# Layer 3's attention vectors as stationary operands, the value bias as columns, the output elu from PSUM, 14 warm-up transposes, and new orders of steps

## The diff under test

- The products of layer 3's weights with its vectors no longer have the 128x128 weight blocks stationary and 2 columns moving. GpSimd copies the vectors into zeroed blocks of 32 columns (`AR`), these are the stationary operands, and the weights move in 256 columns, into four 32-row strips of one PSUM bank. ScalarE copies that bank out, TensorE turns it in 4 transposes, and ScalarE copies the columns into W3 and W4.
- Layer 1's value bias is loaded as columns (`BV`), not as a block of equal rows that TensorE transposes.
- The vectors are loaded ahead of the turned weights, under a semaphore of their own.
- The output's elu: VectorE writes min(scale·x, 0) and scale·x straight from PSUM, ScalarE does the exponential alone.
- Warm-up transposes before the first real work: 14, not 36.
- The tables of the order of steps are replaced on TensorE, ScalarE, GpSimd and VectorE.

```diff
     "sp":
         "9g0 16g1 8b0 8b1 1e0 1d0 1d1 1e1",
     "pe":
-        "2a0 1w0 3a0 2a1 1a0 1a1 2a0 1a1 1a0 1a1 1a0 1w0 2a1 1w0 3a1 2g0 1w0 2g0 1y0 1g0 3y0 2w0 1g1 1g0 1g1 3w0 1g0 "
...
+        "2a0 1w0 2a0 1a1 1a0 2a1 5a0 2a1 3w0 2g0 1w0 2a1 2g0 1w0 2a1 1g0 2y0 1g0 1a1 1y0 1g0 2p0 1g0 2p0 1y0 2p0 2g1 "
...
     "act":
-        "2a0 1w0 6a0 1a1 1a0 1a1 6a0 2a1 1a0 12a1 3g0 1y0 4g0 3y0 2g0 1w0 1g0 1g1 1w0 3g0 1p0 1g0 1p0 1g1 1g0 2p0 2g0 "
...
+        "2a0 1w0 2a0 1a1 3a0 1a1 9a0 8a1 2w0 1g0 3a1 1g0 1a1 1g0 1a1 1w0 1a1 4g0 1y0 4g0 2y0 2g0 1p0 2g0 3p0 3g0 1y0 "
...
     "pool":
-        "1a0 1g0 1a1 1g1 4h0 1h1 1f0 1u0 3h1 1f1 1d0 1e0 1d0 2e0 1d1 1d0 1u1 1e1 1d1 1e1 1d1 1e1",
+        "1w0 1a0 1a1 1g0 1g1 4h0 1h1 1f0 2h1 1u0 1h1 1f1 1d0 3e0 1u1 1d1 2d0 1e1 1d1 1e1 1d1 1e1",
     "dve":
-        "5a0 4a1 1a0 1a1 8g0 1a1 3g1 5g0 3g1 2g0 1g1 1y0 6g0 1g1 6g0 1g1 5g0 1w0 6g0 1h0 5g0 1w0 2g0 1h0 6g0 1y1 6g0 "
...
+        "6a0 3g0 2a1 5g0 3a1 13g0 1w0 1a1 2g1 3g0 1g1 6g0 3g1 2g0 1y0 1g1 3g0 1h0 10g0 1g1 10g0 1h0 2g0 1g1 1h0 8g1 "
...
 }
...
-WARM_UP = 36
+WARM_UP = 14
 RING_BANKS = {"s": 4, "x": 2, "b": 2}
...
         elif stage == "rest":
             yield [("products", 0, 0)]
-            yield from (2 * K - 1) * [[]]
+            yield [("rows", 0, 0)]
+            yield []
             yield [("products", 0, 1)]
-            yield from (2 * K - 1) * [[]]
         elif stage == "bias":
-            yield [("columns", 0, 0)]
             yield [("sum", 0, 0)]
         elif (part, stage) == ("c", "wh"):
             yield [(stage, h, t) for t in range(EARLY_TILES[b])]
...
         W4 = sb("W4", [P, H3 * K, D + 2])
         FF1, FF2 = sb("FF1", [P, K, D]), sb("FF2", [P, K, D])
         A0, A2, A3, A4 = sb("A0", [P, 2]), sb("A2", [P, K, 2]), sb("A3", [P, K, H3, 2]), sb("A4", [P, K, 2])
+        AR, BV = sb("AR", [P, K, H3 + 1, Q]), sb("BV", [P, K])
         BQK, B1 = sb("BQK", [P, 2, K]), sb("B1", [P, K])
         BO, B2, GAMMA, BETA = (sb(n, [P, D]) for n in ("BO", "B2", "GAMMA", "BETA"))
...
         exc = [x.rearrange("p k n -> p (k n)") for x in xtg]
-        bv_rows, bv_columns = ex[:, 0:D], ex[:, D:2 * D]
+        product_rows = ex[:, 0:2 * D]
         Z = {p: sb(f"Z{p}", [P, T, N]) for p in "gb"}
...
         s_early = sem("first_weights_loaded")
+        s_vectors = sem("attention_vectors_loaded")
+        s_spread = sem("attention_vectors_spread")
         s_turned = sem("turned_weights_loaded")
         s_qkv = sem("query_key_value_weights_loaded")
         s_w = sem("weights_loaded")
...
             for b in range(1, B):
                 sp.dma_start(xb[:, b], x[b]).then_inc(x_loaded[b], 16)
-            for dst, name in ((A2, "a2"), (A3, "a3"), (A4, "a4"), (hts[:, 0:T * N], "w3t"),
-                              (whf_flat[:, 2 * P:2 * P + K * D], "w2t"), (whb_flat[:, 0:T * N], "w4t")):
+            for dst, name in ((A3, "a3"), (A4, "a4"), (A2, "a2")):
+                load(dst, name, s_vectors)
+            for dst, name in ((hts[:, 0:T * N], "w3t"), (whf_flat[:, 2 * P:2 * P + K * D], "w2t"), (whb_flat[:, 0:T * N], "w4t")):
                 load(dst, name, s_turned)
             for dst, name in ((BQK, "bqk"), (WQ, "wq"), (WK, "wk"), (WV, "wv")):
                 load(dst, name, s_qkv)
             def late_loads():
-                for dst, name in ((bv_rows, "bv"), (WO, "wo"), (BO, "bo"), (W2, "w2"), (W3, "w3"), (W4, "w4"), (FF1, "f1"),
+                sp.dma_start(BV[:, :], w["bv"][0:1, :].rearrange("o (k p) -> (o p) k", k=K), allow_slow_non_contiguous=True).then_inc(s_w, 16)
+                for dst, name in ((WO, "wo"), (BO, "bo"), (W2, "w2"), (W3, "w3"), (W4, "w4"), (FF1, "f1"),
                                   (B1, "b1"), (FF2, "f2"), (B2, "b2"), (GAMMA, "gamma"), (BETA, "beta")):
                     load(dst, name, s_w)
...
             def attention_weights():
+                pe.wait_ge(s_vectors, 16 * N_VECTORS)
                 pe.wait_ge(s_turned, 16 * N_TURNED)
                 job = jobs["w", 0, "products", 0, 0]
                 free(job)
                 for k in range(K):
                     for o in range(K):
-                        pe.matmul(job.bank[:, 2 * k:2 * k + 2], w2t[:, o, k * P:(k + 1) * P], A2[:, o, :],
+                        last = pe.matmul(job.bank[:, 2 * k:2 * k + 2], w2t[:, o, k * P:(k + 1) * P], A2[:, o, :],
                                   start=o == 0, stop=o == K - 1)
-                for k in range(K):
+                last.then_inc(job.full, 1)
+                yield
+                pe.wait_ge(s_spread, 1)
+                job = jobs["w", 0, "rows", 0, 0]
+                free(job)
+                for o in range(K):
                     for h in range(H3):
-                        c = 2 * K + 8 * k + 2 * h
-                        for o in range(K):
-                            last = pe.matmul(job.bank[:, c:c + 2], w3t[:, h, o, k * P:(k + 1) * P], A3[:, o, h, :],
-                                             start=o == 0, stop=o == K - 1)
-                        if h % 2 == 1:
-                            if (k, h) == (K - 1, H3 - 1):
-                                last.then_inc(job.full, 1)
-                            yield
+                        pe.matmul(job.bank[Q * h:Q * (h + 1), 0:D], AR[:, o, h, :], w3t[:, h, o, :],
+                                  start=o == 0, stop=o == K - 1)
+                yield
+                for o in range(K):
+                    for a in range(G4):
+                        last = pe.matmul(job.bank[Q * a:Q * (a + 1), D:2 * D], AR[:, o, H3, :], w4t[:, o, a * D:(a + 1) * D],
+                                         start=o == 0, stop=o == K - 1)
+                last.then_inc(job.full, 1)
+                yield
+                drained(job)
                 job = jobs["w", 0, "products", 0, 1]
                 free(job)
-                for k in range(H3 * K):
-                    for o in range(K):
-                        last = pe.matmul(job.bank[:, 2 * k:2 * k + 2], w4t[:, o, k * P:(k + 1) * P], A4[:, o, :],
-                                         start=o == 0, stop=o == K - 1)
-                    if k % 2 == 1:
-                        if k == H3 * K - 1:
-                            last.then_inc(job.full, 1)
-                        yield
+                for k in range(2 * K):
+                    last = pe.transpose(job.bank[:, k * P:(k + 1) * P], product_rows[:, k * P:(k + 1) * P], ident[:, :])
+                last.then_inc(job.full, 1)
+                yield
             def value_bias():
                 pe.wait_ge(s_w, 16 * N_LOADS)
-                job = jobs["w", 0, "columns", 0, 0]
-                free(job)
-                for k in range(K):
-                    last = pe.transpose(job.bank[:, k * P:(k + 1) * P], bv_rows[:, k * P:(k + 1) * P], ident[:, :])
-                last.then_inc(job.full, 1)
-                yield
-                drained(job)
                 job = jobs["w", 0, "sum", 0, 0]
                 free(job)
                 for k in range(K):
-                    last = pe.matmul(job.bank[:, 0:D], bv_columns[:, k * P:(k + 1) * P], WO[:, k, :],
+                    last = pe.matmul(job.bank[:, 0:D], BV[:, k:k + 1].broadcast_to([P, P]), WO[:, k, :],
                                      start=k == 0, stop=k == K - 1)
                 last.then_inc(job.full, 1)
                 yield
...
                 job = jobs["w", 0, "products", 0, 0]
                 act.wait_ge(job.full, job.count)
-                act.activation(W2[:, :, D:], job.bank[:, 0:2 * K].rearrange("p (k c) -> p k c", k=K), ACT.Copy)
-                act.activation(W3[:, :, :, D:], job.bank[:, 2 * K:2 * K + 2 * H3 * K]
-                               .rearrange("p (k h c) -> p k h c", k=K, h=H3), ACT.Copy).then_inc(job.drained, 1)
-                yield
+                act.activation(W2[:, :, D:], job.bank[:, 0:2 * K].rearrange("p (k c) -> p k c", k=K),
+                               ACT.Copy).then_inc(job.drained, 1)
+                yield
+                job = jobs["w", 0, "rows", 0, 0]
+                yield from evacuate(job, product_rows, job.bank[:, :])
                 job = jobs["w", 0, "products", 0, 1]
-                yield from evacuate(job, W4[:, :, D:], job.bank[:, 0:2 * H3 * K].rearrange("p (k c) -> p k c", k=H3 * K))
+                act.wait_ge(job.full, job.count)
+                act.activation(W3[:, :, :, D:], job.bank[:, 0:D].rearrange("p (k h c) -> p k h c", k=K, h=H3)[:, :, :, 0:2],
+                               ACT.Copy)
+                act.activation(W4[:, :, D:].rearrange("p (a k) c -> p k a c", a=G4),
+                               job.bank[:, D:2 * D].rearrange("p (k a c) -> p k a c", k=K, a=G4)[:, :, :, 0:2],
+                               ACT.Copy).then_inc(job.drained, 1)
+                yield
             def evacuate(job, dst, src):
...
                     act.wait_ge(*elu_done["b"].at(b, h))
                 else:
-                    read = jobs["w", 0, "sum", 0, 0]
```

(80 more changed lines are left out.)

## The program it belongs to

```python
def _gat_heads(x, adj, W, a):
    Wh = jnp.einsum('bnf,hfo->bhno', x, W)
    f1 = jnp.einsum('bhno,ho->bhn', Wh, a[:, :O])
    f2 = jnp.einsum('bhno,ho->bhn', Wh, a[:, O:])
    e = f1[:, :, :, None] + f2[:, :, None, :]
    ...
    attn = jax.nn.softmax(e, axis=-1)
    return jnp.einsum('bhnm,bhmo->bhno', attn, Wh)
h = jax.nn.elu(_gat_heads(enc_inputs, adj, W_heads, a_heads))
h = jnp.transpose(h, (0, 2, 1, 3)).reshape(B, N, -1)
out = _gat_heads(h, adj, W_out[None], a_out[None])[:, 0]
out = jax.nn.elu(out)
ffn = jnp.maximum(out @ w1 + b1, 0.0) @ w2 + b2
y = ffn + out
...
return (y - mu) / jnp.sqrt(var + LN_EPS) * ln_gamma + ln_beta
```

## The kernel as it stood

| | before |
|---|---|
| time, median of 3 runs | 340.19 us (339.52 to 340.39) |
| profiled execution, slowest core | 359.2 us span |
| TensorE matmul busy | 325.1 us, 91% |
| VectorE busy | 213.7 us, 59% |
| ScalarE busy | 207.2 us, 58% |
| GpSimd busy | 33.1 us, 9% |
| mean granted TensorE clock, slowest core | 0.884 |
| TensorE share of the chain that ended last | 77% |

### One profiled run, no edit

One profiled execution on the slowest core, in us unless ns is written; L12 is line 12 of the kernel. 1 busy time (PEld: TensorE's weight loads), 2 busy tenths in 40 slices (PEclk: granted clock), 3 DMA queues, 4 the chain that ended last, 5 costly groups with the idle time before them and its releaser, 6 DMA issues.

```text
span 359.2 us, 5002 instructions; the slowest of 8 cores (355.9 to 359.2 us)
## 1 busy us (share of the span) xinstructions
PE 325.1 (91%) x1646; PEld 227.2 (63%) x1646; DVE 213.7 (59%) x551; ACT 207.2 (58%) x467; POOL 33.1 (9%) x35
## 2 busy tenths in 40 slices
PE   8599999999848896999999999999999999998750
PEld 8599575654525473775758484788576765886640
DVE  0436686887998879867562556243435475215796
ACT  1794357788747735873647741465859682246610
POOL 0102100000310002130100001000000100011342
PEclk9989998999978778888888888888889999999995
DMA  7996041355466555761322140005050432000011
GB/s 211 300 320 211 2 109 39 88 119 118 95 142 135 117 121 136 170 145 39 79 49 70 21 96 0 2 0 117 2 118 1 104 81 52 0 0 2 0 58 58
DMA packets 29720, 31.66 MB, mean 88 GB/s; under 512 B 3840, under 2 KB 27648, under 8 KB 29312
## 3 DMA queue, kind: packets, MB, share of 16 engines
q1 hardware_dynamic: 29696, 31.35, 35.2%
HBM read 9.32 MB, written 1.05 MB: 29 GB/s over the span
## 4 chain that ended last, share of the span: by engine, by line
PE 77%; DVE 8%; issue 5%; ACT 5%; POOL 1%; SPq 1%; DMA 1%; POOLq 0%; DVEq 0%; ACTq 0%
PE b_ring L807 17%; PE b_ring L727 9%; PE s_ring L737 9%; PE s_ring L794 6%; PE s_ring L824 4%; PE x_ring L656 4%; PE b_ring L656 4%; PE s_ring L878 4%; PE x_ring L848 3%; PE x_ring L890 3%; PE b_ring L794 3%; PE s_ring L727 2%; PE x_ring L590 2%; DVE Zg L1279 1%; SPq L567 1%
## 5 line engine op out<-in xcount | busy, mean ns | idle before, releaser
L807 PE MATMUL b_ring<-ptb,whb 128*128 128x512 f32 x128 | 64.0, 659 | 0.0
L807 PEld LDWEIGHTS b_ring<-ptb,whb 128*128 128x128 f32 x128 | 26.4, 210 | 31.4 <-issue 31.2
L1019 ACT ACTIVATE Zg<-Zg,GQ 128x512 f32<-128x512 f32 x48 | 34.2, 714 | 19.1 <-DVE GQ L1279 19.0
L1290 DVE STREAM_TRANSPOSE Sg<-Zg 128x512 f32<-128x512 f32 x56 | 37.0, 691 | 4.6 <-DMA ptg<-Sg 2.0
L727 PE MATMUL b_ring<-W,xtb 128*128 128x258 f32 x128 | 35.4, 433 | 0.8 <-ACT xtb L973 0.8
L1279 DVE CUSTOM_DVE_ANT_1 Zg<-s_ring,mask 128x512 f32<-128x512 f32 x48 | 30.6, 680 | 7.7 <-PE s_ring L824 7.7
L727 PEld LDWEIGHTS b_ring<-W,xtb 128*128 128x128 f32 x128 | 27.1, 218 | 8.0 <-issue 2.3
L737 PE MATMUL s_ring<-W,ht 128*128 128x258 f32 x128 | 31.9, 409 | 0.0
L1265 DVE CUSTOM_DVE_ANT_1 Zb<-Zb,mask 128x512 f32<-128x512 f32 x24 | 15.7, 685 | 23.9 <-ACT Zb L988 23.9
L737 PEld LDWEIGHTS s_ring<-W,ht 128*128 128x128 f32 x128 | 26.1, 206 | 4.7 <-issue 0.5
L973 ACT ACTIVATE whb<-b_ring 128x258 f32<-128x258 f32 x32 | 12.2, 384 | 21.6 <-PE b_ring L727 21.5
(11 more groups left out here) (221 smaller groups left out, 601.9 us busy)
## 6 DMA issues: line engine op xcount, KB each, us to landing
ptg<-Sg SPq DMA_DIRECT2D x96, 128.0 KB, 2.7
ptb<-Sb SPq DMA_DIRECT2D x48, 128.0 KB, 2.7
W<-w_dram SPq DMA_DIRECT2D x2, 1024.0 KB, 13.5
ptb<-Sg SPq DMA_DIRECT2D x16, 128.0 KB, 2.7
xb<-x_dram SPq DMA_DIRECT2D x2, 512.0 KB, 5.7
Zb<-adj_dram SPq DMA_DIRECT2D x1, 1024.0 KB, 7.4
ht<-w3t_dram SPq DMA_DIRECT2D x1, 1024.0 KB, 9.4
whb<-w4t_dram SPq DMA_DIRECT2D x1, 1024.0 KB, 13.3
```

The source lines that it names most:

```text
L807: last = pe.matmul(job.bank[:, :], whb[:, h % 2, j, k * P:(k + 1) * P], back_pt("b", b, h)[:, :, :, j, :].rearrange("p a t r -> p t a r"), ...
L1019: act.activation(z, z, ACT.Exp, bias=GQ[:, q % 2, g:g + 1], scale=-1.0, accum_out=zs1[:, t, HG * m + g:HG * m + g + 1]).then_inc(probs["g" ...
L1290: dve.transpose(S[p][:, half, :, tile].rearrange("p c j r -> p c (j r)"), by_c(Z[p][:, t])).then_inc(turned(p, n, t)[0], 1)
```

## A guess before measuring

It took TensorE as the bound from 20 to 80 us (busy 59.5 of 60). Savings of 4.7 us (products), 1 (start) and 1 (elu), 6.7 less about a third, left 4.5: 340.2 - 4.5 = 335.7 us, range 331.5 to 341.

## Timing with the edit

Change in run time: +3.1%.

The change made the kernel slower: 350.56 us (350.10 to 350.64, 4 runs) against 339.97 us (339.52 to 340.39), a ratio of 1.031 (95% interval 1.028 to 1.033), 10.6 us more.

What follows compares the result with a forecast made beforehand.

Steps and rivals of the forecast that it cites:

- The products with stationary vectors take 4.7 us less on TensorE: Layer 3's weight-vector products, ahead of 60 us: 6.9 us becomes 1.9, plus 0.5 for transposes, less 0.25 for value bias.
- About two thirds of that and of the rest arrive at the end: Of 6.7 us saved, about a third is lost between 80 and 160 us, leaving 4.5 us.
- With 14 warm-up transposes the start gains 1 us: At the start, loads were already there after 36 transposes, so first work starts an estimated 1 us earlier, until loads bind.
- The elu from PSUM gains 1 us at the end: Output's elu: ScalarE 1.5 us lighter per half, one 0.64 us relu step off the chain; only last halves open, 1 us.
- the way to the other side: VectorE or ScalarE stands before unready steps, TensorE waits from 80 to 160 us: 6 us more, 343 us; slower 0.15.

Runs made afterwards that it cites:

- the kernel with the old tail: Kernel after with the two steps moved back, 36 warm-up transposes, and mostly the before kernel's orders from graph 1's output head on: 353.3 and 352.0 us.
- the kernel before, second profile: The kernel before, unchanged, run again for a profile because the first profile showed a granted clock of about 0.81 from 100 to 280 us: 339.5 us.

## Review

### Why the prediction was wrong

The prediction was 335.7 us, faster by 4.5; the kernel took 350.6 us. **The main cause of the outcome is the new orders of steps, with the short warm-up: all new operations, under the old orders and with 36 warm-up transposes, took 341.2 us, 9.4 us less than the kernel after.** The largest piece is that the new orders let two additions on GpSimd run beside two masked maxima on VectorE, which then took 2.83 us each and not 0.69.

- *The products with stationary vectors take 4.7 us less on TensorE.* Right as a size: 32 instructions in 1.9 us for 64 in 6.9 us. On the Trainium skill's page "TensorE: Matmul & The Clock Gate", under "The mechanism", matmuls on different 32-wide tiles of the array overlap. The trace agrees: each lasts 0.38 us and starts 0.06 us after the one before it, where full-width matmuls with the same 256 moving columns, the bias sum, start 0.22 us apart (4 in 1.03 us).
- *About two thirds of that and of the rest arrive at the end.* This step failed. With the new products alone the kernel took 1.0004 of its time before. TensorE's share of 99% from 20 to 80 us was taken for a bound, and it was one with almost no room: with less work it was busy for 16.45 of 20 us from 40 to 60 us (19.94 before), where one score product waited 1.29 us for ScalarE and another 2.20 us for VectorE. The lead of 1 to 2 us had gone by 68 us, ahead of the stretch from 80 to 160 us in which a third was expected to be lost.
- *With 14 warm-up transposes the start gains 1 us.* Wrong in sign. That the first transposes followed the 36 without a gap did not say how early the loads had landed: in the kernel after they land at 6.0 to 7.1 us, and the first transposes had started at 8.1 us, so about 1 us could be had. But TensorE was idle for 2.13 us before, and its next 16 matmuls took 3.55 us and not 2.03. With 36 again, the kernel after took 346.65 us in one run, 3.9 us less; the mean of its cores fell by 1.6 us.
- *The elu from PSUM gains 1 us at the end.* Wrong. It takes relu out of the chain, but VectorE reads each half twice (0.88 and 0.86 us), and VectorE has the norms to do in that stretch. Added to the new products under the old orders it cost 1 us; in the kernel after, with the two halves interleaved, the stretch from the second half of the attention to the end is 26.9 us long, and 26.6 us before.
- *The new orders could lose time (343 us, given as the way to the other side), because steps meet that are not ready while TensorE waits between 80 and 160 us.* The side was right; the size was too small, the chance too low, and the way another. Up to 149 us the slowest core had lost 0.9 us and the mean of the cores nothing. The largest piece is one that no wait in the trace names: GpSimd's two additions of 2.8 us ran beside two masked maxima on VectorE, which took 2.83 us and not 0.69. With those two steps moved back, the kernel took 346.55 us, 4.0 us less. The Trainium skill's page "SBUF — State Buffer", section "Who interferes with whom", states a rule for this: a VectorE instruction with two inputs in SBUF and a GpSimd instruction that reads SBUF contend for a shared pair of ports, which is an exclusive lock; one with a single input does not contend, unless it runs in a mode that uses both ports. The trace agrees: the mask (scores and mask from SBUF) ends 0.55 us after the addition, and the turns of blocks, with one input, took 0.62 us each beside one. A scaling with one tile as its input did not go free: it took 2.44 us beside an addition and 0.41 us elsewhere, in the kernel before as well (2.44 us at 319.14 us), so it is no part of the difference. These lines are of the kernel after:

```profile
320.61 2.35 POOL L1200 TENSOR_TENSOR xb<-xb,BETA 128x1024 f32<-128x1024 f32 x1
320.68 2.44 DVE L1427 TENSOR_SCALAR ob<-ob,MVe,RSe 128x256 f32<-128x256 f32 x1 [0.81 <-POOL RSe L1220]
```

- *Not shown by a run, only read from the traces*: between head 0's and head 3's products of graph 0 there are 4.0 us more (2.4 us on three cores). VectorE finishes the norm of graph 1 there before it scales head 0's output, 1.0 us after that product has ended, and TensorE waits for VectorE and ScalarE in four places, 2.6 us in all, against 0.4 us in the kernel before. At graph 1's output head it is 2.3 us more, on every core. There TensorE's order has three feed-forward products of graph 0 ahead of the first half of the attention, and the old one had two; the third takes 1.89 us, and the kernel with the old tail, which had four, took 1.2 us more again to that point. The idle time of VectorE in this place, 3.23 us until GpSimd has added a bias, is not the cause: it was 3.39 us before, and the fourth mask came 23.4 us after the output head's first product there and 21.5 us now. First the kernel before, second profile, then the kernel after:

```profile
303.60 1.97 PE L950 MATMUL x_ring<-FF,qkt 128*128 128x256 f32 x8 [0.16 <-ACT qkt L1161]
...
305.67 0.69 DVE L1478 TENSOR_TENSOR ob<-x_ring,ob 128x512 f32<-128x512 f32 x1 [3.39 <-PE x_ring L950]
305.84 3.62 PE L794 MATMUL s_ring<-whf,ptb 128*128 128x256 f32 x16
...
307.92 0.68 DVE L1265 CUSTOM_DVE_ANT_0 Zb<-Zb,mask 128x512 f32<-128x512 f32 x1
```

```profile
313.44 1.89 PE L939 MATMUL x_ring<-qkt,FF 128*128 128x256 f32 x8
314.22 0.69 DVE L1492 TENSOR_TENSOR ob<-x_ring,ob 128x512 f32<-128x512 f32 x1 [3.23 <-POOL ob L1207]
314.83 0.68 DVE L1261 CUSTOM_DVE_ANT_0 Zb<-Zb,mask 128x512 f32<-128x512 f32 x1
...
316.84 3.69 PE L793 MATMUL s_ring<-whf,ptb 128*128 128x256 f32 x16
```

The pieces do not sum to the time. In the time of the slowest core the collision and the warm-up are worth 4.0 and 3.9 us alone and 4.4 us together, in the mean span of the cores 2.5, 1.6 and 3.4 us. With both undone the kernel still took 346.1 us, 4.9 us more than the new operations under the old orders. That rest lies in the orders. The traces place it in the two stretches of the last point (4.0 and 2.3 us, less 1.6 us that the interleaved halves of the elu save at the end); which step of them costs it was not isolated.

### What to carry to other kernels

A share of 99% on one engine over a stretch says that this engine is full, not how far the next limit is: before a saving on it is counted, look for the stretch after it in which another engine sets the pace, and ask what arrives there earlier. When the order of steps is laid anew, compare GpSimd's position against VectorE's instructions with two SBUF inputs, since a wait between them appears as a longer instruction and in no list of waits; mean times per form show it (the masks' mean went from 687 to 879 ns). Change operations and orders in separate steps, so that a good operation isn't judged by a bad order.

### What the runs showed of the hardware

- A masked maximum on VectorE that runs beside a GpSimd addition shows 2.83 us in place of 0.69, and the delay is booked as busy time of VectorE. GpSimd's addition was longer too, 2.80 us against 2.37, beside a mask.
- TensorE loses speed in the middle of the kernel too. On the slowest core of the kernel after, it was idle for 2.76 us at 99 us, and then four score projections took 3.61 us, with a granted clock of 0.59 from 102 to 106 us, near the lower of its two levels (1.2 GHz of 2.4); on a core that had been idle for only 1.62 us the same four took 1.95 us at a clock of 1.00. That is 1.7 us of this core's time. It does not explain the spread of the cores (341.4 to 348.6 us, and 334.9 to 337.3 us before): the same four took 1.96 us on the cores that needed 347.2 and 347.4 us.

```profile
101.74 3.61 PE L877 MATMUL s_ring<-xtg,WQ 128*128 128x512 f32 x4 [2.76 <-DVE GQ L1275]
```

```profile
102.00:106.00 4.00, 4.00 (x6) 1.53 (x6) 3.65 (x12) 1.54 (x5) 1.02 (x1) 0.59 0.61 131
```

- At the start the granted clock does not always tell: from 8 to 20 us it is 1.00 on the slowest core after the change and 0.50 on another, and the 16 matmuls of layer 0 took 3.55 us on the one and 3.80 us on the other, against 2.03 us after 36 transposes. The durations of one form, set side by side, do.
